# Attention's first batch and first weights prepared inside the modulation stage

## What was changed

A new class `AttFront` owns the tiles and signals of attention's run-up. In the modulation stage SyncE loads batch 0 of x after the first piece of `wmod`; GpSimd splits the first pair's weights and fetches the second pair's; VectorE normalises batch 0; TensorE transposes it; ScalarE writes the whole and the high half of the modulated rows, VectorE the low half; SyncE stages the first pair's weights. The columns of shifts and scales are formed directly, with 128 columns of `wmod` as the stationary side and `c_act` as the moving one, for layer 0's two halves and layer 1's second half. As rows only the gates of both layers and layer 1's first shift and scale are formed and stored. Attention starts with the first projection, and its SyncE waits for layer 1's row stores instead of the modulation stage. Moved functions are shown where they are new or changed.

```diff
-def modulation_stage(nc, io, keep):
...
+class AttFront:
...
+    def load(self, sp, b):
+        sp.dma_start(self.x_in[:], self.tokens(self.io["x"], b)).then_inc(self.x_loaded.sem, 16)
+    def stage(self, sp, a, p):
+        sp.dma_start(self.staged[:, a].bitcast(F32), self.w_qk[:, bass.ds(p * 2 + a, 1)].rearrange("p o m n -> p (o m) n").bitcast(F32)
+                     ).then_inc(self.stage_loaded[a].sem, 16)
+    def stage_first(self, sp):
+        sp.wait_ge(self.w_split.sem, self.w_split.after(0, 2))
+        for a in range(2):
+            self.stage(sp, a, 0)
...
+    def split(self, pool, p, more):
+        nc = self.nc
+        for n in range(4):
+            pool.wait_ge(self.raw_loaded[n].sem, self.raw_loaded[n].after(p, 16))
+            dst, src = self.place(n, p, 0)
+            nc.gpsimd.tensor_copy(dst, src).then_inc(self.w_high.sem, 1)
+            pool.wait_ge(self.w_high.sem, self.w_high.after(p, n + 1))
+            dst, src = self.place(n, p, 1)
+            nc.gpsimd.tensor_tensor(dst, src, self.place(n, p, 0)[0].bitcast(F32), ALU.subtract).then_inc(self.w_split.sem, 1)
+            if more:
+                wait_apart(pool, self.w_split.sem, self.w_split.after(p, n + 1))
+                self.fetch(pool, n, p + 1)
...
+    moments_links = 3
+    def moments(self, dve, b):
+        link, count = self.linker(dve, b, 0)
+        dve.wait_ge(self.x_loaded.sem, self.x_loaded.after(b, 16))
+        moments_of_rows(self.nc, link, self.x_in, self.stats, self.mv, self.var_eps).then_inc(self.link_n.sem, 1)
+        assert count[0] == self.moments_links - 1, count[0]
+    def normalise(self, dve, b):
+        link, count = self.linker(dve, b, self.moments_links)
+        dve.wait_ge(self.link_n.sem, self.link_n.after(b, self.moments_links))
+        root_by_halving(self.nc, link, self.var_eps, self.root_tmp, self.rstd)
+        assert count[0] == self.link_n.per, count[0]
+        norm_rows(self.nc, self.x_in, self.x_in, self.mv, self.rstd).then_inc(self.ln_done.sem, 1)
+    def transpose_x(self, pe, b):
+        pe.wait_ge(self.ln_done.sem, self.ln_done.after(b, 1))
+        for k in range(KD):
+            for t in range(TILES):
+                mm = self.nc.tensor.transpose(self.proj[:, k, t * P:(t + 1) * P], self.x_in[:, t, k * P:(k + 1) * P], self.keep["ident"][:])
+            mm.then_inc(self.ht_in_psum.sem, 1)
+    def modulate_first(self, act):
+        for k in range(KD):
+            scale, shift = (self.keep["mod"][:, 0, n * KD + k, 0:1] for n in (CA, SA))
+            act.wait_ge(self.ht_in_psum.sem, self.ht_in_psum.after(0, k + 1))
+            self.nc.scalar.activation(self.whole_hT[:, k, :], self.proj[:, k, :], ACT.Identity, bias=shift, scale=scale).then_inc(self.ht_whole.sem, 1)
+            self.nc.scalar.activation(self.hT[0][:, k, :], self.proj[:, k, :], ACT.Identity, bias=shift, scale=scale).then_inc(self.ht_high.sem, 1)
+    def low_of_first(self, dve):
+        for k in range(KD):
+            dve.wait_ge(self.ht_whole.sem, self.ht_whole.after(0, k + 1))
+            dve.wait_ge(self.ht_high.sem, self.ht_high.after(0, k + 1))
+            low(self.nc, self.hT[1][:, k], self.whole_hT[:, k], self.hT[0][:, k]).then_inc(self.ht_ready.sem, 1)
+def modulation_stage(nc, io, keep, front):
...
+        gate_rows = [m.sb("gates0", [B, 2 * D]), front.x_res[0:B].rearrange("b t d -> b (t d)")[:, 2 * D:4 * D]]
+        first_rows = front.x_res[0:B].rearrange("b t d -> b (t d)")[:, 0:2 * D]
+        floors = m.sb("floors", [B, 2 * D])
+        signs = m.sb("signs", [B, 2 * D])
+        col_banks = m.ps("col_ps", [P, 2, 512])
+        row_ps = m.ps("row_ps", [B, 3, 512])
+        pieces = [slice(n, n + 512) for n in range(0, MODS * D, 512)]
+        groups = [(0, SA), (0, SB), (1, SB)]
+        wide = 2 * KD * B
+        col_ps = [col_banks[:, bank, n:n + wide].rearrange("p (n b) -> p n b", b=B) for bank, n in ((0, 0), (1, 0), (1, wide))]
...
+        @block.sync
+        def _(sp):
+            def load_weights(l, n):
+                at = pieces[n]
+                sp.dma_start(wmod[:, l, :, at], io[f"wmod{l}"][:, at].rearrange("(k p) n -> p k n", p=P)).then_inc(w_loaded[l][n], 16)
+            def gates_of(l):
+                return io["mod_rows"][l].rearrange("b (h m d) -> b h m d", h=2, m=3)[:, :, 2, :]
+            for l in range(2):
+                sp.dma_start(c_in[:, l], io[f"c{l}"].rearrange("p (k b) -> p k b", k=KD)).then_inc(c_loaded, 16)
+            load_weights(0, 0)
+            front.load(sp, 0)
+            for l, n in ((0, 1), (0, 2), (1, 0), (1, 1), (1, 2)):
+                load_weights(l, n)
+            front.stage_first(sp)
+            sp.wait_ge(rows_final[0], 1)
+            sp.dma_start(gates_of(0), gate_rows[0][:].rearrange("b (h d) -> b h d", h=2)).then_inc(stored, 16)
+            sp.wait_ge(firsts_final, 1)
+            sp.dma_start(io["mod_rows"][1][:, 0:2 * D], first_rows).then_inc(front.rows_stored, 16)
+            sp.wait_ge(rows_final[1], 1)
+            sp.dma_start(gates_of(1), gate_rows[1].rearrange("b (h d) -> b h d", h=2)).then_inc(front.rows_stored, 16)
+            sp.wait_ge(stored, 16)
+        @block.gpsimd
+        def _(pool):
+            nc.gpsimd.memset(keep["ident"][:], 0.0).then_inc(zeroed, 1)
+            nc.gpsimd.memset(keep["causal"][:], 0.0).then_inc(zeroed, 1)
+            pool.wait_ge(zeroed, 2)
+            nc.gpsimd.affine_select(out=keep["ident"][:], in_=keep["ident"][:], compare_op=ALU.not_equal, fill=1.0,
+                                    base=0, pattern=[[-1, P]], channel_multiplier=1).then_inc(consts_made, 1)
+            last = keep["causal"][:, S - P:S]
+            nc.gpsimd.affine_select(out=last, in_=last, compare_op=ALU.is_ge, fill=MASKED,
+                                    base=0, pattern=[[-1, P]], channel_multiplier=1).then_inc(consts_made, 1)
+            for n in range(4):
+                front.fetch(pool, n, 0)
+            front.split(pool, 0, True)
+        @block.scalar
+        def _(act):
+            act.wait_ge(c_loaded, 32)
+            nc.scalar.activation(c_act[:], c_in[:], ACT.Silu).then_inc(c_ready, 1)
+            act.wait_ge(first_ready, 1)
+            front.modulate_first(act)
+        @block.tensor
+        def _(pe):
+            def columns(g):
+                l, first = groups[g]
+                for n in range(2 * KD):
+                    at = slice(first * D + n * P, first * D + (n + 1) * P)
+                    for k in range(KD):
+                        mm = nc.tensor.matmul(col_ps[g][:, n, :], wmod[:, l, k, at], c_act[:, l, k, :], start=(k == 0), stop=(k == KD - 1))
+                mm.then_inc(cols_done, 1)
+            def rows(l, out, at):
+                for k in range(KD):
+                    mm = nc.tensor.matmul(out, c_act[:, l, k, :], wmod[:, l, k, at], start=(k == 0), stop=(k == KD - 1))
+                return mm
+            def gates(l, bank):
+                for h, n in enumerate((GA, GB)):
+                    pe.wait_ge(w_loaded[l][h + 1], 16)
+                    mm = rows(l, row_ps[:, bank, h * D:(h + 1) * D], slice(n * D, (n + 1) * D))
+                mm.then_inc(gates_done[l], 1)
+            pe.wait_ge(c_ready, 1)
+            pe.wait_ge(w_loaded[0][0], 16)
+            columns(0)
+            gates(0, 0)
+            pe.wait_ge(w_loaded[1][0], 16)
+            rows(1, row_ps[:, 1, :], pieces[0]).then_inc(firsts_done, 1)
+            pe.wait_ge(consts_made, 2)
+            front.transpose_x(pe, 0)
+            gates(1, 2)
+            columns(1)
+            columns(2)
+        @block.vector
+        def _(dve):
+            def keep_columns(g):
+                l, first = groups[g]
+                dve.wait_ge(cols_done, g + 1)
+                at = first * KD
+                nc.vector.tensor_copy(keep["mod"][:, l, at:at + KD, :], col_ps[g][:, 0:KD, :])
+                return nc.vector.tensor_scalar(keep["mod"][:, l, at + KD:at + 2 * KD, :], col_ps[g][:, KD:2 * KD, :], 1.0, None, ALU.add)
+            def floor_gates(l, bank):
+                dve.wait_ge(gates_done[l], 1)
+                g = row_ps[:, bank, :]
+                nc.vector.tensor_scalar(signs[:], g, 0.0, 2.0, ALU.is_ge, ALU.mult).then_inc(chain, 1)
+                nc.vector.tensor_scalar(floors[:], g, -1.0, None, ALU.mult).then_inc(chain, 1)
+                dve.wait_ge(chain, 4 * l + 2)
+                nc.vector.scalar_tensor_tensor(floors[:], g, 1.0, floors[:], ALU.mult, ALU.max).then_inc(chain, 1)
+                dve.wait_ge(chain, 4 * l + 3)
+                nc.vector.tensor_scalar(floors[:], floors[:], 0.25, None, ALU.max).then_inc(chain, 1)
+                dve.wait_ge(chain, 4 * l + 4)
+                nc.vector.scalar_tensor_tensor(gate_rows[l] if l else gate_rows[l][:], signs[:], -1.0, floors[:], ALU.add, ALU.mult).then_inc(rows_final[l], 1)
+            front.moments(dve, 0)
+            front.normalise(dve, 0)
+            keep_columns(0).then_inc(first_ready, 1)
```

(194 more changed lines are left out.)

## The computation

```python
# x: 8 x 512 x 256; c: 8 x 256; wmod: 256 x 1536, one of each per layer
mod = (silu(c) @ wmod).reshape(8, 6, 1, 256)
sa, ca, ga, sb, cb, gb = (mod[:, i] for i in range(6))
ga = (2 * (ga >= 0) - 1) * maximum(abs(ga), 0.25)
gb = (2 * (gb >= 0) - 1) * maximum(abs(gb), 0.25)
h = layernorm(x) * (1 + ca) + sa
x = x + ga * attention(h)          # layer 0: 16 heads of 128, causal
h = layernorm(x) * (1 + cb) + sb
x = x + gb * feed_forward(h)
# layer 1: the same shape of work, with its own c and wmod, a gated linear
# attention and a 2:4 sparse feed-forward
```

## Baseline

| | before |
|---|---|
| time, median of 3 (lowest to highest) | 2592.56 us (2590.37 to 2593.53) |
| profiled execution: its time, and its span | 2590.72 us, 2589.1 us |
| busy TensorE, VectorE, ScalarE, GpSimd | 2426.2, 1911.9, 1283.3, 340.0 us |
| mean granted TensorE clock | 0.973 of full speed |

### One profiled run, no edit

The page is one execution under the profiler, slowest core; times in us unless marked ns, Lnnn a source line. Parts: engine busy times, 40 slices in busy tenths (PEclk is TensorE's granted clock), DMA queues, the critical chain, the costliest instruction groups (busy, mean ns, idle before and its releaser), DMA issues. The chain is left out here.

```text
span 2589.1 us, 44853 instructions
## 1 busy us (share of the span) xinstructions
PE 2426.2 (94%) x15688; PEld 2115.8 (82%) x15688; DVE 1911.9 (74%) x4704; ACT 1283.3 (50%) x2867; POOL 340.0 (13%) x331
## 2 busy tenths in 40 slices
PE   4999999999999999999999999987999999779997
PEld 2999999999999999999998788874776777658887
DVE  4777777777777777777777777876777776469997
ACT  1555555555555555555555333324555455335552
POOL 4710000000000000000220232331222232110000
PEclk7999999999999999999999999996999999889999
DMA  4411112112121121121210111022011000121111
GB/s 137 148 61 58 67 49 76 49 49 80 52 76 49 41 84 49 49 76 49 100 69 21 36 54 50 29 62 70 29 38 40 31 32 19 48 71 35 54 37 45
DMA packets 83545, 146.83 MB, mean 57 GB/s; under 512 B 6448, under 2 KB 60096, under 8 KB 83280
## 3 DMA queue, kind: packets, MB, share of 16 engines
q1 hardware_dynamic: 79888, 133.49, 14.7%
q0 software_dynamic: 3520, 11.54, 1.4%
HBM read 61.02 MB, written 16.88 MB: 30 GB/s over the span
## 5 line engine op out<-in xcount | busy, mean ns | idle before, releaser
L653 ACT ACTIVATE att_probs<-att_probs,att_neg_top 128x128 f32<-128x128 f32 (+3 forms) x512 | 283.4, 555 | 264.6 <-DVE att_neg_top L742 261.5
L742 DVE CUSTOM_DVE_ANT_0 att_probs<-att_work,keep_causal 128x128 f32<-128x128 f32 (+3 forms) x512 | 227.5, 488 | 73.0 <-PE att_work L66 62.2
L71 DVE TENSOR_TENSOR att_probs_tl<-att_work,att_probs_th 128x384 fp32r<-128x384 f32 (+1 forms) x384 | 206.0, 591 | 4.4 <-ACT att_probs_th L665 4.4
L64 PE MATMUL att_proj<-moef_first_hTh,att_staged 128*128 128x512 f32 x512 | 200.7, 392 | 5.7 <-DVE moef_first_hTl L71 3.9
L65 PE MATMUL att_proj<-moef_first_hTl,att_staged 128*128 128x512 f32 x512 | 201.8, 394 | 0.0
L66 PE MATMUL att_proj<-moef_first_hTh,att_staged 128*128 128x512 f32 x512 | 201.7, 394 | 0.0
L633 ACT ACTIVATE att_qkTh<-att_proj 128x512 fp32r<-128x512 f32 x256 | 148.8, 587 | 86.3 <-PE att_proj L66 86.2
L665 ACT ACTIVATE att_probs_th<-att_work 128x384 fp32r<-128x384 f32 (+1 forms) x384 | 174.1, 533 | 23.8 <-PE att_work L537 23.8
L71 DVE TENSOR_TENSOR att_qkTl<-att_proj,att_qkTh 128x512 fp32r<-128x512 f32 x256 | 165.0, 683 | 17.6 <-ACT att_qkTh L633 17.6
L537 PE MATMUL att_work<-keep_ident,att_probs 128*128 128x128 f32 x1280 | 164.0, 275 | 10.2 <-DVE att_probs L750 10.2
L750 DVE TENSOR_SCALAR att_probs<-att_probs,att_inv_total 128x128 f32<-128x128 f32 (+3 forms) x512 | 169.1, 394 | 4.5
(11 more groups left out here) (536 smaller groups left out, 7196.5 us busy)
## 6 DMA issues: line engine op xcount, KB each, us to landing
att_staged<-moef_arena SPq DMA_DIRECT2D x128, 512.0 KB, 2.9
att_x_in<-in_x_dram SPq DMA_DIRECT2D x8, 512.0 KB, 5.5
att_raw<-in_wqk_dram POOLq DMA_DIRECT2D x16, 256.0 KB, 3.3
att_x_res<-in_x_dram SPq DMA_DIRECT2D x8, 512.0 KB, 5.0
x<-att_raw SPq DMA_DIRECT2D x8, 512.0 KB, 3.3
moe_residual<-x SPq DMA_DIRECT2D x8, 512.0 KB, 4.6
x<-moey_rows SPq DMA_DIRECT2D x8, 512.0 KB, 3.2
spf_residual<-x SPq DMA_DIRECT2D x8, 512.0 KB, 4.6
```

The costliest lines, as they stand in the source:

```text
L64: nc.tensor.matmul(out, still[0], moving[0], start=start, stop=False, **kw)
L71: return nc.vector.tensor_tensor(out, whole, high.bitcast(F32), ALU.subtract)
L653: nc.scalar.activation(row, row, ACT.Exp, bias=neg_top[:, i:i + 1], scale=-1.0, accum_out=total[:, i:i + 1]).then_inc(exp_done.sem, 1)
L742: nc.vector.tensor_tensor_reduce(out=probs[:, off[i]:off[i + 1]], in0=work[:, bank, col:col + n], in1=keep["causal"][:, S - n:S], scale=-s ...
```

## A guess before measuring

The stretch where the change acts was taken as bound by latency, not a busy engine. The first projection starting near 28.5 instead of 44.95 us takes 16.4 us off 2592.6, giving 2576 us, range 2571 to 2583.

## Measured

Run time stayed within half a per cent, down by 0.24%.

| | before | changed |
|---|---|---|
| median (lowest to highest), 13 runs each | 2590.60 us (2587.33 to 2593.53) | 2585.10 us (2577.95 to 2588.28) |
| ratio to before, 95% interval | | 0.9976 (0.9968 to 0.9985) |
| profiled execution: its time, and its span | 2590.72, 2589.1 us | 2584.83, 2583.2 us |

The change is faster by 0.24%, 5.5 us between the medians; 2576 us was forecast, with a range from 2571 to 2583. The time lies above the range.

The account below looks back on a forecast made before the run.

Parts of the forecast that it names:

- the run-up: Before attention's first projection: put beside the modulation, it lets that projection start near 28.5 us instead of 44.95, 16.4 us less.
- the start of the first projection: After the modulation stage: near 28.5 us instead of 44.95, from the stage's end near 26.5 and 1.7 us to the next issue.
- The load of x: At the run-up's start: issued at about 2.4 us, 3.9 us to landing stretched to 6, so moments start near 8.4.
- moments to normalised rows: VectorE's normalising in the run-up: 8.9 us as before, giving 17.3 us for the rows.
- the stage was to end near 26.5: Modulation stage: ends near 26.5 us, after VectorE's serial tail of floor chains, copies and low halves.
- GpSimd was to finish its split near 22: GpSimd in the run-up: 12.9 us of splitting, started near 8, ends near 22 with fetches, so isn't last.
- VectorE's tail: Behind the normalised rows: two floor chains about 3 us each, column and row copies about 1.5, two low halves about 1.5.
- The modulated halves by ScalarE: Late in the run-up: ScalarE's halves, like TensorE's transposes, fit beside VectorE's serial tail.
- The 2 to 4 us set aside: Run-up: VectorE and GpSimd working side by side may stretch single steps, costing 2 to 4 us.
- that the gain reaches the end: Attention and later: same instructions in the same order, so the run-up's saving of 16.4 us reaches the end nearly whole.
- The slower end that was named: TensorE's 2426 us busy: a granted clock 1% lower costs 24 us, ending at about 2600 us; slower was given 0.02.

## Review

### Why the prediction was wrong

**What was right: the run-up.** The prediction put the start of the first projection near 28.5 us instead of 44.95 (the end that it gave the modulation stage, 26.5 us, and the 1.7 us behind it make 28.2), and it started at 27.74. The load of x was put at 6 us to its use and took 4.8 (2.33 to 7.17); moments to normalised rows were put at 8.9 and took 8.4 (7.17 to 15.54); the stage was to end near 26.5 and VectorE ended at 25.98; GpSimd was to finish its split near 22 and its last subtraction ended at 20.59. That the end came so close is in part luck: the normalised rows were 1.8 us early, and VectorE's tail behind them took 10.4 us instead of 9.2. The modulated halves by ScalarE, which were to fit beside that tail, made VectorE wait for 1.14 and 0.64 us. The 2 to 4 us set aside in case VectorE and GpSimd, side by side, stretched single steps were not needed: the normalising step took 2.54 us instead of 2.01, but the whole from moments to rows was shorter than before. The gain was 17.2 us at the first projection, with 16.4 forecast there, and 16.7 at the first scores.

**What was wrong: that the gain reaches the end.** The prediction took attention to be unaffected, because its loops hold the same instructions in the same order. The same instructions ran slower. A batch of attention went from 170.60 to 172.01 us, at a granted clock of 1.00 and with TensorE busy nearly throughout, and of the 16.7 us ahead at the first scores 5.9 were left at attention's last store; between the medians 5.5 us were won, and 16.4 had been forecast. The diff shows where to look, in its allocations: tiles that are filled during modulation come from the other end of SBUF, and their starts moved from a multiple of 128 bytes to 96 bytes past one.

**The main cause, with its numbers.** The staged query and key weights are the stationary side of twelve matmuls of 512 columns per head. At 96 bytes past a multiple of 128, the twelve take 2803 ns instead of 2743. That is 60 ns over 128 heads, 7.7 of the 10.8 us lost between the first scores and attention's last store. With that tile alone put back on a multiple of 128, the changed kernel ran the twelve in 2743 ns; with it alone moved by 96 bytes, the kernel before ran them in 2806 ns and took 2599.4 us instead of 2591.1. With all large tiles of that group back on a multiple of 128 but left in their new neighbourhood, a batch took 170.59 us, the time between attention's first and last store was 1168.4 us (1168.5 before, 1176.9 in the changed kernel), and the kernel took 2572.1 us, 0.9923 (0.9899 to 0.9946) of before. That is 4 us below the forecast's 2576; but in the profiled execution 2.8 us of the gain over before lie behind attention's last store (1162.1 us to the end instead of 1164.9), where neither the change nor the padding acts. At the old addresses a batch took 170.59 us as well, and the kernel 2577.1 us.

**The rivals.** The rearranged code, or another phase between the engines, would have kept a batch near 172 us in the last two of those runs, which changed addresses and nothing else. As the cause of the slower batches it is ruled out. So is the neighbourhood, that is, which tiles lie near each other. The Trainium skill's page "SBUF — State Buffer" says in its section "SBUF: two separate sides" that on the engines' side only the port pair shared by VectorE and GpSimd makes an engine wait, and that TensorE never waits for another at its ports; the traces agree as far as the new neighbourhood cost a batch nothing (170.59 us aligned there, 170.60 before). The transfers that refill the staged weights are no cause either: in the changed kernel's trace, 92 of 126 heads (all but the first two) had no DMA packet under way during their twelve matmuls, and these took 2803 ns in the median like the other 34.

**The slower end that was named.** The prediction's way to a slower end was a granted clock 1% lower. The clock of the profiled execution was 0.976, and 0.973 before; it played no part.

**What stays open.** By which step the start address slows the matmuls isn't shown; the recorded weight loads of these twelve last 188 ns in the median in either kernel. With the staged weights alone aligned a batch took 170.96 us; the remaining 0.36 us came back when the weights of values and output, a moving side of 256 columns, were aligned along with the rest; they weren't aligned one by one. The scores, whose own tiles start on a multiple of 128 in all runs, moved with them (31.02 us per batch in the changed kernel, 30.91 with the staged weights aligned, 30.73 with all aligned); why was not tried. The first batch is 1.3 us longer in the aligned kernel from first scores to its store (206.0 against 204.7 us), also not followed up.

### What to carry to other kernels

When a diff moves allocations, compare the start addresses of the operands that the saturated engine reads, before taking its loops as unchanged: the same loop lost 0.8% here to a remainder of 96 bytes. Try the tiles that TensorE reads on a multiple of 128 bytes; 96 bytes of padding gave 13.0 us between the medians of the changed kernel, and 10.2 us at attention's last store (1408.09 against 1418.25), about twice what the change itself gave (5.5 us). To find such a loss, put the same mark of both traces side by side (here the store of each batch): a lead that shrinks by about the same amount in each iteration points to a slower loop body, not to a lost start.

### What the runs showed of the hardware

The start of a stationary operand in SBUF changed the pace of matmuls, at the same granted clock of 1.00. In the kernel before, the twelve matmuls of 512 columns in fp32r took 2743 ns with the staged weights on a multiple of 128 bytes, 2794 ns with a remainder of 64 and 2806 ns with one of 96. In the changed kernel, the first five of a head's second six matmuls started 227 ns apart, in the median, with these weights aligned, and 232 to 237 ns with the remainder of 96. The Trainium skill's page "SBUF — State Buffer", section "Operand start alignment", asks that an operand start at a multiple of its element size, 4 bytes here; all these kernels keep that rule, and the traces show a price, about 60 ns per head, for a start that keeps it and is 96 bytes past a multiple of 128.
